# Taking products out of PSUM first in each step, one normalisation on ScalarE, and the last sums on VectorE alone

### What does this kernel compute?

```python
# layer 0
xn = _ln(x, g_ssm, b_ssm)
dt = softplus(einsum('bsrc,c->bsr', xn, w_dt) + b_dt)
cs = cumsum(dt * -exp(log_A), axis=1)
M = where(tmask, exp(cs[:, :, None, :] - cs[:, None, :, :]), 0)
ssm_out = einsum('btjr,bjrc->btrc', M, xn) + x      # the kernel runs it as a scan
fn = _ln(ssm_out, g_ffn, b_ffn).reshape(b, s, 1024)
h = gelu(fn @ W1 + bb1)                             # W1 is 1024 x 4096
x = ssm_out + (h @ W2 + bb2).reshape(b, s, d, d)    # W2 is 4096 x 1024
# layer 1
t, p, g = Wt @ x, Wp @ x, Wg @ x                    # 512 x 1024 each
att = sums over the batch of a_k * p**k * g, k = 0..2
y = sum over k of att_k * a_k * t**k
z = Wz @ y                                          # 1024 x 512
out = (z - mean) * rsqrt(var + eps) * gn_w + gn_b + x
```

### Which lines change?

In each step of the first half VectorE takes product s-1 from PSUM before it makes the weight sums and the low part, and ScalarE copies P1 or applies the gelu of P2 before it makes the high part; the other gelus stay behind the high part. The eight normalisations of batch 1 behind the scan (128x1024 each) go from VectorE to ScalarE, with a small GpSimd operation for each, minus the mean times the inverse deviation. At the end all eight residual sums of batch 1 are on VectorE, where three were on GpSimd.

```diff
-Z_POOL = (1, 3, 5)
+Z_POOL = ()
...
                     if s == LN_AT + st:
-                        inv_std(3 * ST, (st,))
+                        inv_std(3 * ST, (st,), ST)
...
             def step1(s):            # ScalarE
-                if s + 2 < B * UNITS:
-                    high1(s + 2)
-                elif s + 2 - B * UNITS < 2:
-                    high2(s + 2 - B * UNITS)
                 b, q, p = unit1(s - 1)
...
                     nc.scalar.activation(dst, bank1(b, q, P2), ACT.Gelu, bias=b1[0]).then_inc(sem["g11_ready"], 1)
-                elif p == P5:
+                if s + 2 < B * UNITS:
+                    high1(s + 2)
+                elif s + 2 - B * UNITS < 2:
+                    high2(s + 2 - B * UNITS)
+                if p == P5:
...
+                for st in range(ST):
+                    if s == LN_AT + st + 2:
+                        if st == 0:
+                            act.wait_ge(sem["spilled1"], 16 * KT)
+                        rows = hs1[:, :, st * P:(st + 1) * P]
+                        act.wait_ge(sem["nmr_ready"], X_ACT + ACT_NORM + st + 1)
+                        nc.scalar.activation(rows, rows, ACT.Identity, bias=nmr[:, st:st + 1], scale=rstd[:, st:st + 1])\
+                            .then_inc(sem["norm_act"], 1)
...
-                    if s == LN_AT + st + 2:      # VectorE, of_batch1
-                        if st == 0:
-                            dve.wait_ge(sem["spilled1"], 16 * KT)
-                        normalise(3 * ST, st, rows, rows)
...
             for s in range(1, B * UNITS + 1):    # VectorE
+                b, q, p = unit1(s - 1)
+                ...                              # the takes of P6, P7, P5, P4, P3, as they stood below
                 if s + 1 < B * UNITS:
                     b, q, p = unit1(s + 1)
...
                     low1(s + 2)
                 elif s + 2 - B * UNITS < 2:
                     low2(s + 2 - B * UNITS)
-                b, q, p = unit1(s - 1)
-                ...
                 if s in SPLIT_LOW:
...
-                    pe.wait_ge(sem["norm_ready"], ST + 2 * ST)
+                    pe.wait_ge(sem["norm_act"], ACT_NORM + ST)
```

More of the change, by code:

```diff
@@ L618, in low_l1, with inv_std @@
                     .then_inc(sem["l1_ready"], 1)
-            def inv_std(n, tiles_, negative_mean=False):
+            def inv_std(n, tiles_, negative_means=0):
                 for st in tiles_:
@@ L627, in inv_std @@
                     nc.gpsimd.tensor_tensor(rstd[:, c], ve[:, c], mhalf[:, 0:1], ALU.pow).then_inc(sem["rstd_ready"], 1)
-                    if negative_mean and st < ACT_NORM:
+                    if st < negative_means:
                         pool.wait_ge(sem["rstd_ready"], n + st + 1)
@@ L643, in _ @@
             pool.wait_ge(sem["ones_ready"], 2)
-            inv_std(0, range(ST), negative_mean=True)
+            inv_std(0, range(ST), X_ACT)
             pool.wait_ge(sem["xr_in"], 16 * ST)
@@ L650, in _ @@
                                         accp[:, :, c], ALU.add).then_inc(sem["radd_pool"], 1)
-            inv_std(ST, range(ST), negative_mean=True)
+            inv_std(ST, range(ST), ACT_NORM)
             for s in range(1, B * UNITS + 1):
@@ L1196, in of_batch1 @@
                         tile_mv(3 * ST, st)
-                    if s == LN_AT + st + 2:
-                        if st == 0:
-                            dve.wait_ge(sem["spilled1"], 16 * KT)
-                        normalise(3 * ST, st, rows, rows)
             for s in range(1, B * UNITS + 1):
+                b, q, p = unit1(s - 1)
+                done = of_pair(b, q)
+                hj, hk = tiles(b, q)
+                bank = bank1(b, q, p)
+                left_, right = slice(0, HALF), slice(HALF, S)
+                if p not in (P1, P2):
+                    dve.wait_ge(sem["f1_done"], f1_unit(b, q, p))
+                if p == P6:
+                    dve.wait_ge(sem["p1_copied"], done)
+                    nc.vector.tensor_tensor(upart_of(b, q)[:], bank, upart_of(b, q)[:], ALU.add).then_inc(sem["u_ready"], 1)
+                elif p == P7:
+                    dve.wait_ge(sem["u_ready"], done)
+                    h_free(b, q, 1)
+                    nc.vector.tensor_tensor(hk[:, right], bank, upart_of(b, q)[:], ALU.add).then_inc(sem["u3_ready"], 1)
+                elif p == P5:
+                    dve.wait_ge(sem["u3_ready"], done)
+                    nc.vector.tensor_tensor(hk[:, right], bank, hk[:, right], ALU.add).then_inc(sem["c22_ready"], 1)
+                elif p == P4:
+                    h_free(b, q, 0)
+                    nc.vector.tensor_tensor(hj[:, right], bank, upart_of(b, q)[:], ALU.add).then_inc(sem["c21_ready"], 1)
+                elif p == P3:
+                    nc.vector.tensor_tensor(hk[:, left_], bank, upart_of(b, q)[:], ALU.add).then_inc(sem["c12_ready"], 1)
                 if s + 1 < B * UNITS:
```

### Where does the old version spend its time?

The page is one execution under the profiler, slowest core; times in us unless marked ns, Lnnn a source line. Parts: engine busy times, 40 slices in busy tenths (PEclk is TensorE's granted clock), DMA queues, the critical chain, the costliest instruction groups (busy, mean ns, idle before and its releaser), DMA issues.

```text
span 1749.2 us, 19636 instructions
## 1 busy us (share of the span) xinstructions
PE 1661.4 (95%) x7500; PEld 1361.4 (78%) x7500; DVE 1024.1 (59%) x1388; ACT 643.6 (37%) x960; POOL 231.3 (13%) x170
## 2 busy tenths in 40 slices
PE   4598999999999999999999999999999999999995
PEld 2487778878778888878888888888888888888884
DVE  4987757785987787763437754435677212431234
ACT  5384553335543333332222322223423111433233
POOL 2301100020000000001212123200000122226222
PEclk9799999999999999999999999999999999999997
DMA  6233435631277776776557766447688111116112
GB/s 258 104 113 133 145 108 169 187 115 49 105 280 250 261 246 233 261 265 253 180 192 256 266 200 193 144 145 272 209 294 295 37 48 49 48 61 213 64 36 96
DMA packets 113884, 298.80 MB, mean 171 GB/s; under 512 B 11648, under 2 KB 28160, under 8 KB 113792
## 3 DMA queue, kind: packets, MB, share of 16 engines
q1 hardware_dynamic: 113264, 297.55, 50.0%
q10 hardware_dynamic: 528, 0.00, 0.0%
HBM read 217.82 MB, written 79.69 MB: 170 GB/s over the span
## 4 chain that ended last, share of the span: by engine, by line
PE 81%; DVE 9%; ACT 3%; issue 3%; POOL 2%; DMA 2%; SPq 0%; DVEq 0%; ACTq 0%; POOLq 0%
PE A L1418 20%; PE A L1420 19%; PE A L1419 19%; PE C L1418 7%; PE C L1420 7%; PE C L1419 7%; DVE st L979 2%; DVE wr_l L1116 1%; ACT wr_h L713 1%; DVE hs L1041 1%; POOL xz L691 1%; DMA zr<-x_mid 1%; PE C L1443 1%; PE C L1436 1%; DVE xz L992 1%
## 5 line engine op out<-in xcount | busy, mean ns | idle before, releaser
L1418 PE MATMUL A<-act_h,wr_h 128*128 128x512 f32 x788 | 312.9, 397 | 19.2 <-DVE stage L1244 10.4
L1420 PE MATMUL A<-act_h,wr_l 128*128 128x512 f32 x788 | 309.0, 392 | 0.0
L1419 PE MATMUL A<-act_l,wr_h 128*128 128x512 f32 x788 | 308.6, 392 | 0.0
L1116 DVE TENSOR_TENSOR wr_l<-raw,wr_h 128x512 fp32r<-128x512 f32 x216 | 148.7, 689 | 155.1 <-ACT wr_h L713 153.9
L726 ACT ACTIVATE w_h<-wq 128x512 fp32r<-128x512 f32 x112 | 70.7, 632 | 413.7 <-PE C L1420 327.3
L713 ACT ACTIVATE wr_h<-raw 128x512 fp32r<-128x512 f32 x216 | 135.6, 629 | 207.8 <-PE A L1420 168.6
L1123 DVE TENSOR_TENSOR w_l<-wq,w_h 128x512 fp32r<-128x512 f32 x112 | 77.8, 694 | 220.9 <-ACT w_h L726 220.9
L1418 PEld LDWEIGHTS A<-act_h,wr_h 128*128 128x128 f32 x788 | 149.0, 189 | 56.7 <-DVE stage L1244 13.2
L1418 PE MATMUL A<-w_h,hr_h 128*128 128x512 f32 x448 | 174.5, 390 | 3.3 <-DVE stage L1252 2.2
L1420 PE MATMUL A<-w_h,hr_l 128*128 128x512 f32 x448 | 174.3, 389 | 0.0
L1419 PE MATMUL A<-w_l,hr_h 128*128 128x512 f32 x448 | 174.3, 389 | 0.0
(11 more groups left out here) (198 smaller groups left out, 2514.4 us busy)
## 6 DMA issues: line engine op xcount, KB each, us to landing
h_raw<-left SPq DMA_DIRECT2D x112, 512.0 KB, 4.6
wq<-w SPq DMA_DIRECT2D x224, 256.0 KB, 3.2
raw<-slabs SPq DMA_DIRECT2D x96, 512.0 KB, 3.7
left<-stage SPq DMA_DIRECT2D x58, 512.0 KB, 2.8
a<-left SPq DMA_DIRECT2D x32, 512.0 KB, 7.1
left<-a SPq DMA_DIRECT2D x32, 512.0 KB, 6.5
left<-sa SPq DMA_DIRECT2D x16, 512.0 KB, 2.7
acc<-x_mid SPq DMA_DIRECT2D x16, 512.0 KB, 4.6
```

The source lines that it names most:

```text
L1116: nc.vector.tensor_tensor(wr_l[:, g % RING, :], source1(b, q, p), wr_h[:, g % RING, :].bitcast(F32), ALU.subtract).then_inc(sem["w1l_ready ...
L1418: nc.tensor.matmul(dst, hi, rhs_hi, start=first, stop=False, skip_group_check=onto)
L1419: nc.tensor.matmul(dst, hi, rhs_lo, start=False, stop=False, skip_group_check=onto)
L1420: return nc.tensor.matmul(dst, lo, rhs_hi, start=False, stop=last, skip_group_check=onto)
```

### What were the times without the change?

| | |
|---|---|
| median of 3 runs | 1749.86 us (1749.52 to 1753.67) |
| profiled execution, and its span | 1751.05 us, 1749.2 us |
| TensorE matmul busy | 1661.4 us, 95% |
| VectorE busy | 1024.1 us, 59% |
| ScalarE busy | 643.6 us, 37% |
| GpSimd busy | 231.3 us, 13% |
| 120 to 350 us: TensorE, VectorE, ScalarE busy | 219.55, 162.37, 108.85 us |
| 350 to 600 us: TensorE, VectorE, ScalarE busy | 240.68, 197.70, 112.89 us |
| 130 to 140 us: TensorE, VectorE busy, granted clock | 5.80, 9.93 us, 0.94 |
| 140 to 150 us: granted clock | 0.89 |
| 170 to 180 us: granted clock | 0.85 |
| 360 to 370, 370 to 380, 380 to 390 us: TensorE busy | 10.00, 8.23, 8.47 us |
| the same three: VectorE busy | 9.61, 9.90, 9.20 us |
| 390 to 400 us: granted clock | 0.83 |

### What was expected?

The prediction took TensorE to bound the first half, idling mostly for products to leave PSUM. It summed 13 us (waits), 2.5 (clock) and 2.5 (end) to 18 us off 1749.9, giving 1732 us, between 1725 and 1741.

### Did it help?

Faster: a run takes 1.4% less time than it did.

The changed kernel takes 1725.71 us in the median of 4 runs (1724.55 to 1731.79), against 1751.76 us before (4 runs, 1749.52 to 1754.96): a ratio of 0.9863, with a 95% interval from 0.9848 to 0.9878. The profiled execution took 1724.55 us, its span 1722.7 us, 26.5 us less than before.

The account below looks back on a forecast made before the run.

Parts of the forecast that it names:

- The take stands behind a low part that waits for the same product: First half, VectorE: take queues behind low part, which awaits ScalarE's high part, startable only once the same product is done.
- more with a weight sum: First half, VectorE: a take ends later than about 1.9 us after its product if a weight sum intervenes; no size.
- A take ends about 1.9 us after its product: First half: 0.64 + 0.64 + 0.60 us from product to take's end; with the take first, 0.6 us.
- 13 of the 18.7 us of waits come back: TensorE's PSUM waits, 120 to 600 us: 13 of 18.7 us saved; activations' low parts still fill VectorE at 130 to 140.
- 2.5 us from the clock: Granted clock at 0.83 to 0.94 in four 10 us stretches, worth about 5 us; 2.5 us counted as gain.
- The low part has slack behind the take: First half, VectorE: with the take first, the low part has two units of slack; a unit lasts about 2.7 us.
- The feared waits of 1 us in 30 steps: Counter-case: late high and low parts add 1 us waits in 30 odd steps, ending near 1753 us; slower given 0.02.
- The P1 copy sheds a high part: First half, ScalarE: P1 copy no longer stands behind a high part; its TensorE wait was 5.2 of the 18.7 us.
- The normalisation relieves VectorE where it is full: Normalisation removes 8 x 0.72 = 5.8 us from full VectorE, gives half-idle ScalarE 8 x 1.23 = 9.8 us.
- 2.5 us at the end: Tail: last VectorE sum ends near 1742.7, not 1745.8 us; 2.5 of 3.1 us counted as stores come closer together.

### Why was the prediction right, and where its terms were off?

The kernel went from 1751.76 to 1725.71 us. The main cause is that VectorE takes a finished product out of PSUM (the take) before it makes the low part of the weights, for which it needs the high part from ScalarE. With that move alone the kernel took 1729.65 us against 1751.38 us, and with everything but that move 1743.88 us against 1751.01 us. The prediction named this as the largest term and gave the right direction, but 1732 us was 6 us too high: it counted 18 us, as 13 of TensorE's waits, 2.5 of its clock and 2.5 at the end, and 26 us came. The result lies 0.7 us inside the lower end of its range (1725 us), so the range held only just.

- **The take stands behind a low part that waits for the same product.** Right as to the order, and it is the order that counts: with the take behind the weight sums and only ahead of the low part the kernel took 1728.65 us against 1751.01 us, as good as at the very front. So the prediction's "more with a weight sum" is not borne out as a cost of its own in time.
- **A take ends about 1.9 us after its product.** True of the steps in which VectorE had time to wait (145 waits for ScalarE's high part, 156.7 us in all, before), but TensorE did not stop there. At eight of nine stops for a take of P7 or P5, VectorE had been working without a pause of more than 0.2 us since the product ended, which is what the prediction also said: the waits come where VectorE is nearly full. At the first of them, at 131 us, the take started 3.6 us after its product; with the take moved ahead it started 2.53 us earlier as measured from the steps before, 1.93 us by two sums and the low part that no longer stood ahead and 0.60 us by the idle time saved in the step before, and that stop was gone. Why the sums may stay ahead of the take at no cost is not shown: without the low part alone (0.60 us) and with the 0.60 us saved, an estimate from the same rows gives 1.20 of the 1.61 us of that stop.
- **13 of the 18.7 us of waits come back.** Right for the waits that it counted: the waits for P7, P5 and P1 fell from 18.7 to 5.7 us. Its reason held for half of what was left: 2.9 us are one wait at 136 us, where the activations' low parts still fill VectorE; the others are at 376 us (1.1) and 489 us (1.7). It missed 3 us of other idle time, 2.2 us for the last take at the start of the second half and 1.0 us at 417 us, for which the profile names no releaser. All idle time of TensorE between the first matmuls of the two halves fell from 22.1 to 6.1 us, by 16.0.
- **2.5 us from the clock.** Nearly right for the clock, but TensorE's busy time for the same matmuls fell by 6.8 us there (656.74 to 649.93), and the rest of that was in no term. In stretches of 10 us the granted clock fell to 0.94, 0.89, 0.98, 0.85 and 0.83 before, worth 5.1 us if each shortfall is taken times 10 us, and to 0.84 and 0.98 after, worth 1.8 us. So rows of the clock explain 3.3 us. Most of the other 3.5 us is what a stop costs beyond its idle time. At the first stop before (start, duration):

```profile
130.61 0.39 PE L1420 MATMUL A<-act_h,wr_l 128*128 128x512 f32 x1
132.61 0.50 PE L1418 MATMUL A<-act_h,wr_h 128*128 128x512 f32 x1 [1.61 <-DVE stage L1244]
132.95 0.40 PE L1419 MATMUL A<-act_l,wr_h 128*128 128x512 f32 x1
```

Matmuls start 0.23 us apart while TensorE runs. Here two of them start 2.00 us apart and the next one 0.34 us later, 1.88 us more than two steps of 0.23, and only 1.61 us of it are idle time: a stop costs some 0.27 us of busy time. TensorE stopped 16 times before and 4 times after, so 12 stops fewer are about 3.2 us. This is an estimate, but it fits two other kernels. With the take alone moved (8 stops, clock worth 1.7 us) it gives 5.6 us off the busy time before, and 5.5 us were measured (651.26); with the normalisation alone moved (14 stops, clock worth 1.7 us) it gives 3.9 us, and 3.8 us were measured (652.95).
- **The low part has slack behind the take.** Right: TensorE waited 0.3 us for it in the whole changed kernel. The feared waits of 1 us in 30 steps did not come.
- **The P1 copy sheds a high part.** A minor point. ScalarE's new order alone took 1749.39 us against 1751.38 us, with an interval that holds no change, while the take alone cut the copy's wait from 5.2 to 1.4 us. With VectorE less late, the units fall differently against ScalarE's work; that reason was argued, not tried.
- **The normalisation relieves VectorE where it is full.** Not shown as a gain in time. Alone it gave 1752.37 us against 1751.38 us, with an interval that holds no change, although TensorE's idle time from 350 to 410 us fell from 4.0 to 2.6 us. With the take alone it was 4.0 us (busy 56.03 of 60 us) and with the whole change 1.1 us (busy 58.90). So it may be worth 2.9 us beside the take, though ScalarE's order differs between those two kernels as well, and no run isolates it. The whole change is 3.9 us faster than the take alone (1725.71 and 1729.65 us), and 2.6 of these are the tail's.
- **2.5 us at the end.** Right: from the last statistics of z to the end it was 21.1 us before and 18.5 us with the sums on VectorE, in the changed kernel and with that edit alone. Sums that had taken up to 3.37 us beside GpSimd's took 1.22 us each. GpSimd's three sums before (durations min/median/max in ns) were:

```profile
L695 POOL TENSOR_TENSOR xz<-xz,acc x3: 2352/3314/3333, 1734.7 to 1740.3; 128x1024 f32<-128x1024 f32 x3
```

The Trainium skill, "SBUF — State Buffer", section "SBUF: two separate sides", says that VectorE with two SBUF inputs and GpSimd share a port pair by an exclusive lock, where the loser blocks for a whole instruction; the trace agrees with it as far as it goes, as VectorE's longest sum was 2.15 us over its time alone, less than GpSimd's shortest sum of 2.35 us.

The terms as measured in the two profiles: 16.0 us of idle time and 6.8 us of busy time in the first half, 1.2 us between it and the tail, 2.6 us in the tail, less 0.1 us ahead of it, make the 26.5 us.

### What carries over to other kernels?

On an engine that works its queue in order, put the instruction that frees a buffer for the bottleneck ahead of the one that waits for a third engine, above all if that wait ends only with the same event. Here that took 21.7 us off, with no work removed. Idle time of the helper engine in front of such an instruction is where to look (VectorE stood idle 156.7 us in front of low parts), but it is not the price: in the changed kernel VectorE is still idle for 75.1 us there and for 63.1 us at takes. The price is read at the bottleneck's stops, from the end of the product to the start of its take, and a stop costs a little more than the idle time that the profile shows. Judge a relief of work and a reordering separately: eight normalisations of 0.72 us taken off VectorE, 5.8 us, gave nothing that could be measured alone.

### What did the hardware show that was not expected?

The granted clock did not dip after the same waits in every execution. In the profile of the kernel with the normalisation alone moved, TensorE's waits were much as before (8.8 us for P7, 5.8 for P1, 2.8 for P5). Its rows at 140, 170, 200 and 390 us, and then those of the kernel before (stretch, its length; busy time of TensorE, its weight load, VectorE, ScalarE and GpSimd; granted clock, DMA share, GB/s):

```profile
140.00:150.00 10.00, 10.00 (x50) 8.37 (x49) 8.26 (x14) 5.96 (x14) 1.15 (x2) 1.00 0.58 192
170.00:180.00 10.00, 10.00 (x50) 8.34 (x48) 5.95 (x11) 6.92 (x15) 1.25 (x2) 1.00 0.44 158
200.00:210.00 10.00, 9.75 (x40) 7.93 (x41) 5.98 (x11) 4.41 (x11) 1.12 (x2) 0.83 0.29 94
390.00:400.00 10.00, 10.00 (x62) 8.77 (x61) 4.30 (x7) 5.57 (x8) 0.00 (x0) 1.00 0.35 107
```

```profile
140.00:150.00 10.00, 10.00 (x45) 8.24 (x44) 6.91 (x13) 6.13 (x13) 1.27 (x2) 0.89 0.39 131
170.00:180.00 10.00, 10.00 (x44) 8.16 (x43) 7.01 (x12) 4.13 (x8) 1.26 (x2) 0.85 0.33 123
200.00:210.00 10.00, 8.01 (x40) 6.41 (x39) 9.36 (x16) 5.29 (x12) 1.94 (x3) 1.00 0.56 179
390.00:400.00 10.00, 9.28 (x42) 7.73 (x43) 5.30 (x9) 4.14 (x7) 0.00 (x0) 0.83 0.30 106
```

At 140, 170 and 390 us the clock is at 1.00 against 0.89, 0.85 and 0.83, while at 200 us it is at 0.83 against 1.00, the one stretch below 1.00 from 90 us to the end of the first half. All shortfalls there are worth 1.7 us against 5.1 before, and that execution, at 1745.09 us, was the fastest of ten up to 1755.62 us. So one profile's clock is a poor measure of what a change gives, and an edit worth 2 us hides in that spread.
